# Other times in the static plan of a four-engine kernel: a tile's later pieces, its front work, and attention over the rest of an image's period

## The diff under test

Only planned times change, and with them the order of the instructions on SyncE, TensorE, ScalarE and VectorE. No instruction is added or taken away. In a tile's planned period of 45.3 us the pieces behind the projection move later by 3 to 6 us, the front work on VectorE moves from 30 and 33 to 23 and 25.5 (between the first norm at 20 and the second, now at 31 and 33), and an image's load from 33 to 37. An expert takes 1.28 us of the plan instead of 1.45. An attention chunk is planned as a seventh of what is left up to 66 us before the next image's load: 78.2 us or 84.7 us (the images have 24 or 25 tiles), and 72.0 us for the last image, instead of 71.0.

```diff
 class Plan:
-        self.load = gathered_at(last_tile(n)) + 33
+        self.load = gathered_at(last_tile(n)) + 37
...
-        self.product = 1.45
+        self.product = 1.28
...
-        self.chunk = 71.0
+        later = gathered_at(last_tile(n + 1)) + 37 if n + 1 < N else self.attend + 570
+        self.chunk = (later - 66 - self.attend) / CHUNKS
         self.step = self.chunk / KT
...
# SyncE, tiles(): x2 is stored, the next x is loaded
-                        yield gathered_at(t) + 31
+                        yield gathered_at(t) + 35.5
...
# TensorE, backs()
-                        yield now + 14.2
+                        yield now + 14.5
                         pe.wait_ge(sampT_ready, t + 1)
...
-                        yield now + 19
+                        yield now + 22
                         pe.wait_ge(x1_ready, t + 1)
...
-                        yield now + 19.4
+                        yield now + 22.4
                         pe.wait_ge(x1T_ready, t + 1)
...
-                        yield now + 23.5
+                        yield now + 26.5
                         pe.wait_ge(hT_ready, t + 1)
...
# ScalarE, fronts()
-                        yield front_at(t, 35)
+                        yield front_at(t, 28)
...
# ScalarE, backs()
-                        yield now + 13.6
+                        yield now + 13.8
...
-                        yield now + 16
+                        yield now + 19
                         root(2 * t + 1)
-                        yield now + 19.3
+                        yield now + 22.3
...
-                        yield now + 19.5
+                        yield now + 22.5
                         act.wait_ge(h_ready, t + 1)
...
-                        yield now + 26.5
+                        yield now + 32
                         root(2 * t + 2)
...
# VectorE, fronts()
-                            yield gathered_at(t - 3) + 30
+                            yield gathered_at(t - 3) + 23
                             corner_weights(t - 1)
                         if t < TILES:
-                            yield front_at(t, 33)
+                            yield front_at(t, 25.5)
                             positions(t)
...
# VectorE, backs()
-                        yield now + 15
+                        yield now + 18
                         dve.wait_ge(y_ready, t + 1)
...
-                        yield now + 17
+                        yield now + 20
                         norm(g1, b1, xin[:, s], x1[:], 2 * t + 1, x1_ready)
-                        yield now + 25
+                        yield now + 31
                         dve.wait_ge(m_ready, t + 1)
...
-                        yield now + 27.5
+                        yield now + 33
                         norm(g2, b2, x1[:], x2[:, s], 2 * t + 2, x2_ready)
```

More of the change, by code:

```diff
@@ L1229, in fronts @@
                 def fronts():
-                    yield front_at(0, 32)
+                    yield front_at(0, 25)
                     dve.wait_ge(consts_landed, 16 * len(names))
```

## The computation

```python
# layer 0: deformable convolution, then an MLP
xp = x @ w_in + b_in
h = gelu(batch_norm(depthwise_conv3x3(x)))
offset, mask = h @ w_off + b_off, softmax(h @ w_msk + b_msk)      # 4 groups x 9 points
y = einsum(bilinear_sample(xp, offset), mask) @ w_out + b_out
x = x + gamma1 * layer_norm(y, ln1_g, ln1_b)
x = x + gamma2 * layer_norm(gelu(x @ w_fc1 + b_fc1) @ w_fc2 + b_fc2, ln2_g, ln2_b)
# layer 1
x = x + conv3x3(group_norm(x)) @ W
# layer 2: t is x as tokens
u = layer_norm(t); q, k, v = u @ Wq + bq, u @ Wk + bk, u @ Wv + bv
t = t + q * sum(k * v, axis=1)
t = t + expert_choice_ffn(layer_norm(t))                          # 64 experts take 8 tokens each
# layer 3
u = layer_norm(t); t = t + softmax(u @ u.T) @ u
t = t + top2_of_8_experts(layer_norm(t))
```

## The kernel as it stood

| | |
|---|---|
| time, median of 3 runs | 9993.64 us (9992.71 to 10000.46) |
| the profiled execution's own time | 9978.17 us |
| its span | 9976.4 us |
| GpSimd busy | 6677.6 us, 67% |
| VectorE busy | 6227.8 us, 62% |
| TensorE busy | 6169.6 us, 62% |
| ScalarE busy | 2688.8 us, 27% |
| mean granted TensorE clock | 0.758 of full speed |

### One profiled run, no edit

How to read it: one execution, slowest core, us unless ns; L and a number is a source line. 1 busy time by engine, 2 the same in 40 slices (tenths; PEclk the granted TensorE clock), 3 DMA queues, 4 the chain that set the end, 5 groups by cost and what they waited for, 6 DMA issues and landing times.

```text
span 9976.4 us, 104005 instructions
## 1 busy us (share of the span) xinstructions
PE 6169.6 (62%) x33916; PEld 4232.7 (42%) x33916; DVE 6227.8 (62%) x14589; ACT 2688.8 (27%) x6234; POOL 6677.6 (67%) x7062
## 2 busy tenths in 40 slices
PE   4554255775567654775557745675557755576678
PEld 3443232553345432553335523454325533355356
DVE  6877565666666665666756666566656666566424
ACT  3333222322222222322222212222223212222222
POOL 5777777776777677766777677776777767776000
PEclk6666576887778776887768866787768867688889
DMA  4444325222422125212342125221252224321120
GB/s 150 129 138 133 99 64 183 60 56 68 161 86 57 55 71 185 63 55 69 104 142 60 52 70 167 80 58 54 71 189 60 57 68 129 118 59 52 60 92 6
DMA packets 582854, 905.71 MB, mean 91 GB/s; under 512 B 153488, under 2 KB 306960, under 8 KB 580252
## 3 DMA queue, kind: packets, MB, share of 16 engines
q0 software_dynamic: 225792, 462.87, 16.5%
q1 hardware_dynamic: 356520, 436.19, 13.3%
HBM read 788.36 MB, written 97.26 MB: 89 GB/s over the span
## 4 chain that ended last, share of the span: by engine, by line
POOL 31%; DVE 28%; PE 22%; issue 12%; ACT 6%; DMA 1%; SPq 0%; DVEq 0%; ACTq 0%; POOLq 0%
POOL got L583 31%; DVE samp L1314 10%; DVE got L1312 6%; PE bank L735 6%; PE bank L724 3%; PE bank L663 3%; PE bank L925 2%; DVE xt L1528 2%; PE back_bank L653 1%; DVE st L1337 1%; ACT L1009 1%; PE bank L593 1%; ACT L1002 1%; ACT hT L1006 1%; ACT wide L1138 1%
## 5 line engine op out<-in xcount | busy, mean ns | idle before, releaser
L583 POOL DMA_INDIRECT got<-patch_table,idx x7056 | 6675.1, 946 | 2541.7 <-issue 2128.6
L735 PE MATMUL bank<-rows,wide 128*112 128x129 f32 (+1 forms) x11200 | 1648.0, 294 | 489.4 <-ACT wide L1138 488.3
L735 PEld LDWEIGHTS bank<-rows,wide 128*112 128x112 f32 (+1 forms) x11200 | 1510.6, 192 | 846.2 <-ACT wide L1138 612.9
L1314 DVE TENSOR_REDUCE samp<-got 128x128 f32<-128x4608 f32 x196 | 1553.0, 7924 | 6.7
L1312 DVE TENSOR_TENSOR got<-got,front_bank 128x4608 f32<-128x4608 f32 x196 | 969.5, 4946 | 328.5 <-DMA got<-patch_table,idx 327.2
L1138 ACT ACTIVATE wide<-bank 128x448 f32<-128x448 f32 (+1 forms) x1400 | 736.4, 540 | 1320.4 <-PE bank L724 1315.2
L724 PE MATMUL bank<-uq,flat 128*128 128x448 f16 (+1 forms) x2800 | 1053.2, 377 | 16.6 <-ACT uq L1026 15.7
L1528 DVE SCALAR_TENSOR_TENSOR xt<-bank,share,xt 112x128 f32<-112x128 f32 x1792 | 626.4, 350 | 296.4 <-PE bank L925 244.6
L1329 DVE TENSOR_TENSOR y<-back_bank,c_b_fc 128x128 f32<-128x128 f32 x196 | 56.8, 290 | 1175.8 <-PE back_bank L653 1175.8
L925 PE MATMUL bank<-c_r_w,u4T 128*112 128x512 f32 x896 | 534.9, 696 | 346.4 <-DVE xt L1528 206.5
L724 PE MATMUL bank<-flat 128*128 128x448 f16 (+1 forms) x1400 | 527.3, 377 | 0.0
(11 more groups left out here) (233 smaller groups left out, 9466.8 us busy)
## 6 DMA issues: line engine op xcount, KB each, us to landing
ring<-in_e_w SPq DMA_DIRECT2D x1024, 256.0 KB
got<-patch_table,idx POOLq DMA_INDIRECT x7056
patch_table<-ring SPq DMA_DIRECT2D x224, 256.0 KB
rows<-in_xT SPq DMA_DIRECT2D x8, 1822.0 KB, 9.7
features<-sel SPq DMA_DIRECT2D x8, 1568.0 KB, 5.8
featT<-features SPq DMA_DIRECT2D x196, 64.0 KB
xin<-in_x SPq DMA_DIRECT2D x196, 64.0 KB
x_dram<-x SPq DMA_DIRECT2D x196, 64.0 KB
```

The source lines that it names most:

```text
L583: pool.indirect_dma_start(got[:, t % 2, k], None, table, bass.IndirectOffsetOnAxis(ap=idx[:, t % 3, k:k + 1], axis=0))\
L735: mm = nc.tensor.matmul(bank[3 + a // 2][0:TT, (a % 2) * V1:(a % 2 + 1) * V1], E[0:k, g % 4, a * TT:(a + 1) * TT], val[0:k, t, :], start=( ...
L1314: V.tensor_reduce(samp[:].rearrange("p (g c) -> p g c", g=GROUPS), got[:, s].rearrange("p (g k) (q c) -> p g c (k q)", g=GROUPS, q=4), AX. ...
```

## A guess before measuring

GpSimd's gathers were taken to bound the kernel over most of its span, with 343.4 us of stalls to regain. 9994 - 240 (70% of them) + 10 (lost at the end) = 9764 us, range 9670 to 9950.

## On the chip

New time over old: 0.9689, so faster.

The changed kernel takes 9686.4 us (median of 4 runs, 9660.4 to 9697.85) against 9993.17 us before in the same comparison: a ratio of 0.9689, 95% interval 0.9668 to 0.971, 307 us less. The range of 9670 to 9950 us held it; the forecast of 9764 us was 78 us too high.

What follows compares the result with a forecast made beforehand.

Steps and rivals of the forecast that it cites:

- GpSimd's gathers bound the kernel, and 343.4 us is the most that the order can give back: GpSimd over most of the span: 8803.7 us its own; its 66 waits for VectorE's reduction, 343.4 us, are the ceiling.
- The front work fits into the wait for fc2 and shortens VectorE's stream: VectorE, each late tile: 4.4 us of front work fits into 7.95 us idle; times 66 late tiles, 290 us.
- The change moves two things, the front work and attention: Whole plan: no work removed; only front work moves ahead into idle time and attention spreads over more of the period.
- Spreading attention brings the rest: Attention over 547 or 593 us instead of 497: 13 to 14 steps a tile period, not 16; lag spread out.
- 70% of the stalls regained: GpSimd's waits for the reduction: front work and spreading together regain 70% of 343.4 us, 240 us.
- 10 us lost at the end: End of kernel: nearly 10 us go back, as the last but one image's attention ends close to the last load.
- The strongest way to the other side: Joints of attention and next load: 7 joints cost 15 us each and stalls remain, 10,100 us; slower given 0.10.
- Nothing for the work after the last gather: The 700 us after the last gather: same work under nearly the same plan, so no gain counted.

## Looking back

### Why the prediction was right in the mechanism, and what it had wrong

The change has four pieces: front work of coming tiles moved between a tile's two norms on VectorE; the tile's other pieces planned 3 to 6 us later; an expert planned at 1.28 us instead of 1.45; attention planned over the rest of an image's period (the spread). The front work is the positions and weights of tiles still to be gathered; fc2 is the second product of a tile's MLP, whose result the second norm needs. A stall is a wait of GpSimd for VectorE's reduction of an earlier tile, which frees the gather's buffer.

The main cause, outright: GpSimd, which issues 36 gathers for each tile, stood 343 us before the change because VectorE's reduction of an earlier tile was late; after it stood 20 us in the profiled execution. VectorE was late in large part because its fixed order put a piece that had to wait (for the result of fc2, 1176 us of waiting in all) ahead of pieces that were ready. The front work of coming tiles moved into that wait brings 191 us alone (9795 us against 9985 us in the same comparison); put back behind the second norm in the changed kernel it costs 206 us (9893 us against 9686 us). The tile's later pieces bring another 149 us on top of it (9645 us against 9795 us). These two pieces, without the experts' and attention's new times, make a kernel faster than the whole change: 9645 us against 9686 us, of which 10 us lie between the times that the kernel before took in the two comparisons (9983 and 9993 us).

All eight kernels bear out that these stalls are nearly the whole account. Span of the profiled execution, GpSimd's wait for the reduction, and their difference, in us; the last column is from the last reduction's start to the end:

| kernel | span | stalls | span less stalls | tail |
|---|---|---|---|---|
| before | 9976.4 | 343.4 | 9633.0 | 711.9 |
| spread alone | 9940.4 | 313.8 | 9626.6 | 711.9 |
| changed, front work behind the second norm | 9891.3 | 264.3 | 9627.0 | 711.2 |
| front work alone | 9795.6 | 152.0 | 9643.6 | 712.3 |
| front work and experts | 9716.2 | 90.7 | 9625.5 | 715.7 |
| changed, without the spread | 9689.5 | 55.8 | 9633.7 | 716.4 |
| changed | 9658.6 | 20.1 | 9638.5 | 711.5 |
| front work and later pieces | 9645.0 | 3.7 | 9641.3 | 713.7 |

The third column stays within 18 us, while the stalls go from 343 to 4 us. The spans are those of one execution each; the medians give the same order but for the changed kernel with and without the spread, which are level.

Point by point:

- **GpSimd's gathers bound the kernel, and 343.4 us is the most that the order can give back.** Right. The most that any kernel gave back is 340 us of the stalls, with 331 us of span (9976.4 to 9645.0 us).
- **The front work fits into the wait for fc2 and shortens VectorE's stream.** Right. It was priced as 4.4 us times the 66 stalls, 290 us. That was no sound product: a stall is counted at the gather, the saving is made at every tile that is late, and a late tile need not stall. The piece alone gave 191 us, 99 us less.
- **The change moves two things, the front work and attention.** This step failed. The later planned times of the tile's other pieces were left out of the sum, and they give 149 us beside the front work. The experts' shorter plan was left out too, and it moves the time as well (below). The later pieces leave room for other work of VectorE between a tile's projection, first norm and second norm: its waits for the projection and for fc2 fall from 422 + 541 = 963 us with the front work alone to 226 + 267 = 493 us with both.
- **Spreading attention brings the rest.** Wrong in the main. The spread alone is worth 41 us (9944 us), and taken out of the changed kernel nothing (9683 us against 9686 us). The thought was that 13 to 14 attention steps per tile instead of 16 let VectorE catch up (it is 13.4 or 14.5 by the planned times). With the spread alone VectorE's wait for fc2 was 1299 us, where it had been 1176, and 314 of the 343 us of stalls stayed.
- **70% of the stalls regained.** Too low: 323 of 343 us, 94%, in the profiled execution. The forecast took 240 us off the time and 307 us went; these 67 us and the 10 us of the next point make the forecast 78 us too high. The 70% was not worked out from any row. That the sum came so near is partly luck: it priced the front work 99 us too high, left out 149 us of the later pieces, and a rounded share covered both.
- **10 us lost at the end**, since attention of the last image but one is planned to end 4 us before the last image's load. Not seen: from the last reduction's start to the end it is 711.9 us before and 711.5 us after. The strongest way to the other side, 15 us lost at each of the seven joints where one image's attention meets the next image's load, did not come about either: in the changed kernel no stretch of 1100 us (about an image's period) after the first image has more than 7 us of stalls. The longest single stall, 6.6 us, does lie at the end of an image's attention, at 6707 us.
- **Nothing for the work after the last gather.** Right, by the same 711.9 and 711.5 us.

The Trainium skill's page "Perfetto Trace Analysis", section "Tensor Engine Instruction (MATMUL, LD_WEIGHTS)", says that ScalarE, VectorE and GpSimd are strict FIFO: each takes its instructions in their order. This trace agrees: in the kernel before VectorE stood 7.95 us for fc2, until 1177.56 us, although TensorE's product for the front work behind it had ended by 1158 us and ScalarE's exponential by 1137 us; once the front work stood ahead of fc2's result, VectorE did it in that wait.

What stays open: why the experts' shorter plan takes 81 us off beside the front work alone (9795 to 9714 us), but adds 38 us once the later pieces are there (9645 to 9683 us). It puts attention 22 us earlier in the plan, and with it every piece of attention against the pieces of the tiles; in the first image's attention, from 1800 to 2350 us, the kernel with the experts' shorter plan as well has 8.1 us of stalls in 3 waits, and the one with the front work and the later pieces 0.9 us in 3. Which piece holds up which was not tried. Nor is it shown how the later pieces shorten the two waits: that other work gets into them is argued from the sums of the waits. Also not tried were the later pieces with neither of the others, and the spread beside the front work and the later pieces alone.

### What to carry to other kernels

In a kernel whose engines run a fixed order made from planned times, look for the longest total wait of an engine that is late, and put ready work of later tiles ahead of the piece that waits; here one such move on VectorE was worth 191 us and later planned times for a tile's other pieces 149 us more. Price such a change from the stalls of the bounding engine: they are the ceiling, and with a better order they can nearly vanish (3.7 us of 343 left). Measure the pieces of such a change apart: here a part of it, at 9645 us, was faster than the whole at 9686 us. A plan that is less dense gains little if the engine still stands in front of the same wait: 41 us here.

### What the runs showed of the hardware

GpSimd's indirect DMAs have a cost that the busy share does not show in full. Each takes 946 ns in the mean, and the next starts after another 0.30 us of issue: 36 x 1.25 us = 45 us for a tile. Both figures are the same in all eight kernels. Issue and busy time together are 88% of the span before (8803.7 of 9976.4 us) and 92% in the kernel with the front work and the later pieces (8828.6 of 9645.0 us), where the profile's page says 67% and 69% busy.

The Trainium skill's page "Perfetto Trace Analysis", section "Identifying the Most-Contended Engine", says of GpSimd's occupancy that "it is also a fair measure of how close you are to roofline". Here the measurement differs: at 67% occupancy GpSimd was the engine that bound the time up to the last gather, and had only the 343 us of stalls to give, 3.4% of the span, besides the start and the last image's tail.

TensorE's granted clock hardly moved with the order: in the mean of the span 0.758 of full speed before and 0.769 after, which lies between its two levels of 1.2 and 2.4 GHz.
